# A sort by node: digits turned and spread by TensorE instead of by transfers, and attention's weights fetched earlier

### Which function is being tuned?

```python
edge_index = jnp.stack([src, dst])
x = _layernorm(x + _L0_gnn_ref(x, edge_index, ...), axis=-1)      # 4 rounds of messages
x = _layernorm(x + _L1_gnn_ref(x, edge_attr_64, edge_attr_9, ...), axis=-1)   # attention
x = _layernorm(x + _L2_gnn_ref(x, edge_index, edge_attr_16, ...), axis=-1)
x = _layernorm(x + _L3_gnn_ref(x, edge_index), axis=-1)
# in each: jax.ops.segment_sum(messages, dst, num_segments=n)
```

### Which lines change?

The rows in DRAM and their transfers go. In each turn a matmul turns the 8 low and 8 high digits of the columns to 16 rows in PSUM; VectorE multiplies them with a mask into `rows16`, 16 x 1,024; two pairs of matmuls with ones and with the low half of the ones spread them over all partitions, into PSUM, where the compares read them. The digits' compares read the iota from PSUM instead of SBUF. Attention's weights are loaded by ScalarE's and SyncE's queues behind the last layer's update; the keys by node are written out there as well, and the node rows go out before the nodes are transposed.

```diff
@@ -285,23 +283,28 @@
         kvb2 = tmp("kvb2", [3, OKV], BF16)
         kvb2w = split_work("kvb2w", OKV, tmp)
         hi8, lo8, node8, pos8 = bucket8, pos8, onesw8, rank8
-        node_bc = [hT[:, j * W * P:(j + 1) * W * P] for j in range(2)]
+        lo_bc, node_bc = PS[:, 6 * 512:8 * 512], PS[:, 0:2 * 512]
         oh_loT = hT[:, 2 * W * P:3 * W * P]
         sorting = ctx.enter_context(ExitStack())
 
         def ts(name, shape, dt=F32):
             return sorting.enter_context(nc.sbuf_tensor(name, shape, dt))
 
-        lot = ts("lot", [P, 7 * P], BF16)
-        nodet = ts("nodet", [P, 7 * P])
+        dig16 = ts("dig16", [P, EC8 // W, 2, W], BF16)
+        identb = ts("identb", [P, P], BF16)
+        mine16 = ts("mine16", [2 * W, W, P], BF16)
+        ones16 = ts("ones16", [2 * W, P], BF16)
+        low16 = ts("low16", [2 * W, P], BF16)
+        eighth = ts("eighth", [2 * W, 2])
+        rows16 = ts("rows16", [2 * W, W, P], BF16)
         oh_lo = [ts(f"oh_lo{j}", [P, W, P], BF16) for j in range(2)]
         oh_hi = [ts(f"oh_hi{j}", [P, W, NB], BF16) for j in range(2)]
-        lo_bc = [ts(f"lo_bc{j}", [P, W * P], BF16) for j in range(2)]
+        earlier = ts("earlier", [P, P])
         snap = [ts(f"snap{j}", [P, (W + 1) * NB]) for j in range(2)]
         nodec = ts("nodec", [P, W])
         ties = [ts(f"ties{j}", [P, W]) for j in range(2)]
         tied = ts("tied", [P, W, P], BF16)
-        earlier = ts("earlier", [P, P])
+        iota_ps = bank[2][:, 0:P]
         chosen = ts("chosen", [P, W, NB])
         nrank = ts("nrank", [P, W])
...
 
         def digits_of(k, s_):
             i, j = k.i(s_), k.buf(s_)
-            dve.tensor_tensor(oh_hi[j][:], node_iota[:, 0:NB].unsqueeze(1).broadcast_to([P, W, NB]),
+            dve.tensor_tensor(oh_hi[j][:], iota_ps[:, 0:NB].unsqueeze(1).broadcast_to([P, W, NB]),
                               hi8[:, bass.ds(i * W, W)].unsqueeze(2).broadcast_to([P, W, NB]), ALU.is_equal)
-            dve.tensor_tensor(oh_lo[j][:], node_iota[:].unsqueeze(1).broadcast_to([P, W, P]),
+            dve.tensor_tensor(oh_lo[j][:], iota_ps.unsqueeze(1).broadcast_to([P, W, P]),
                               lo8[:, bass.ds(i * W, W)].unsqueeze(2).broadcast_to([P, W, P]), ALU.is_equal).then_inc(digits.sem, 1)
 
         def columns_dve():
...
             dve.memset(node8[:, EC:EC8], float(NPAD))
+            dve.tensor_copy(iota_ps, node_iota[:])
             dve.tensor_scalar(earlier[:], node_iota[:], lane[:, 0:1], None, ALU.is_lt)
             step(dve.memset(oh_lo[0][:], 0.0))
...
-        def rows_pe():
-
-            pe.wait_ge(done.sem, done.n)
-            pe.nop(nofuse=True)
-            for lo, of in ((4, lo8), (6, node8)):
-                for h in range(0, EC8, P):
-                    w = min(P, EC8 - h)
-                    ins = pe.transpose(PS[0:w, lo * 512 + h:lo * 512 + h + P], of[:, h:h + w], ident[:])
...
-        def rows_sp():
-            sp.wait_ge(rows_kept.sem, rows_kept.n)
-            sp.nop(nofuse=True)
-            w = EC8 // P * P
-            for to, from_ in ((lorow, lot), (noderow, nodet)):
-                rows_out.at(sp.dma_start(to[0:w * P].rearrange("(h t p) -> t h p", t=P, p=P),
-                                         from_[:, 0:w].rearrange("t (h p) -> t h p", p=P)), 16)
-                rows_out.at(sp.dma_start(to[w * P:EC8 * P].rearrange("(t p) -> t p", p=P), from_[0:EC8 - w, w:w + P]), 16)
...
+            dve.tensor_copy(identb[:], ident[:])
+            dve.memset(ones16[:], 1.0)
+            step(dve.tensor_scalar(eighth[:, 0:1], lane[0:2 * W, :], float(W), None, ALU.is_lt))
+            step(dve.tensor_scalar(eighth[:, 1:2], eighth[:, 0:1], float(W), -float(W), ALU.mult, ALU.add))
+            step(dve.tensor_tensor(eighth[:, 1:2], eighth[:, 1:2], lane[0:2 * W, :], ALU.add))
+            dve.tensor_scalar(low16[:], ones[0:2 * W, :], eighth[:, 0:1], None, ALU.mult)
+            dve.tensor_copy(dig16[:, :, 0, :], lo8[:].rearrange("p (n t) -> p n t", t=W))
+            dve.tensor_scalar(dig16[:, :, 1, :], hi8[:].rearrange("p (n t) -> p n t", t=W), float(P), None, ALU.mult)
+            step(dve.tensor_scalar(mine16[:], node_iota[0:2 * W, 0:W].unsqueeze(2).broadcast_to([2 * W, W, P]),
+                                   eighth[:, 1:2], None, ALU.is_equal))
...
-        def places_sp():
+        def places_pe():
+
+
+            pe.wait_ge(done.sem, done.n)
+
             def turn(k):
                 if k.live(0):
-                    i, j = k.i(0), k.buf(0)
-                    if k.has(0, 2):
-                        sp.wait_ge(turned_lo.sem, turned_lo.n + i - 1)
-                        sp.nop(nofuse=True)
-                    sp.dma_start(lo_bc[j][:], lorow[bass.ds(i * (W * P), W * P)].partition_broadcast(P)).then_inc(lo_in[j].sem, 16)
-                    if k.has(0, 2):
-                        sp.wait_ge(tie_set.sem, tie_set.n + i - 1)
-                        sp.nop(nofuse=True)
-                    sp.dma_start(node_bc[j][:], noderow[bass.ds(i * (W * P), W * P)].partition_broadcast(P)).then_inc(node_in[j].sem, 16)
-            turns(sp, NT8, 2, 5, turn)
-
-        def places_pe():
-
-            pe.wait_ge(done.sem, done.n)
-
-            def turn(k):
+                    i = k.i(0)
+                    if k.has(0, 1):
+                        pe.wait_ge(masked.sem, masked.n + i)
+                    pe.nop(nofuse=True)
+                    pe.matmul(bank[3][0:2 * W, 0:P], dig16[:].rearrange("p n d t -> p (n d t)")[:, bass.ds(i * 2 * W, 2 * W)], identb[:],
+                              start=True, stop=True).then_inc(in_rows.sem, 1)
                 if k.live(2):
                     i, j = k.i(2), k.buf(2)
                     pe.wait_ge(snapped.sem, snapped.n + i + 1)
...
                         ins = pe.matmul(bank[4][:, (t + 1) * NB:(W + 1) * NB], oh_lo[j][:, t, :],
                                         oh_hi[j][:, t, :].unsqueeze(1).broadcast_to([P, W - t, NB]), start=False, stop=True, skip_group_check=True)
                     ins.then_inc(prefixed.sem, 1)
+                    pe.wait_ge(masked.sem, masked.n + i + 1)
+                    if k.has(1, 1):
+                        pe.wait_ge(turned_lo.sem, turned_lo.n + i)
+                        pe.wait_ge(tie_set.sem, tie_set.n + i)
+                    pe.nop(nofuse=True)
+                    for h in range(2):
+                        of = rows16[:].rearrange("k t e -> k (t e)")[:, h * 512:(h + 1) * 512]
+                        pe.matmul(lo_bc[:, h * 512:(h + 1) * 512], low16[:], of, start=True, stop=True)
+                        ins = pe.matmul(node_bc[:, h * 512:(h + 1) * 512], ones16[:], of, start=True, stop=True)
+                    ins.then_inc(spread.sem, 1)
             turns(pe, NT8, 2, 5, turn)
 
         def places_act():
...
 
         def places_dve():
             def turn(k):
+                if k.live(1):
+                    i = k.i(1)
+                    dve.wait_ge(in_rows.sem, in_rows.n + i + 1)
+                    if k.has(1, 1):
+                        dve.wait_ge(spread.sem, spread.n + i)
+                    dve.tensor_tensor(rows16[:], bank[3][0:2 * W, 0:P].unsqueeze(1).broadcast_to([2 * W, W, P]), mine16[:], ALU.mult).then_inc(masked.sem, 1)
                 if k.live(2):
                     i, j = k.i(2), k.buf(2)
                     dve.wait_ge(gathered.sem, gathered.n + i + 1)
...
                     digits_of(k, 0)
                 if k.live(1):
                     i, j = k.i(1), k.buf(1)
-                    dve.wait_ge(lo_in[j].sem, lo_in[j].n + k.uses(1) * 16)
+                    dve.wait_ge(spread.sem, spread.n + i + 1)
                     if k.has(1, 1):
                         dve.wait_ge(gathered.sem, gathered.n + i)
-                    dve.tensor_scalar(oh_loT[:], lo_bc[j][:], lane[:, 0:1], None, ALU.is_equal).then_inc(turned_lo.sem, 1)
+                    dve.tensor_scalar(oh_loT[:], lo_bc, lane[:, 0:1], None, ALU.is_equal).then_inc(turned_lo.sem, 1)
                     if k.has(1, 1):
                         dve.wait_ge(tie_set.sem, tie_set.n + i)
                     dve.tensor_copy(nodec[:], node8[:, bass.ds(i * W, W)]).then_inc(column_set.sem, 1)
                     dve.wait_ge(column_set.sem, column_set.n + i + 1)
-                    dve.wait_ge(node_in[j].sem, node_in[j].n + k.uses(1) * 16)
                     for t in range(W):
-                        ins = dve.scalar_tensor_tensor(tied[:, t, :], node_bc[j][:, t * P:(t + 1) * P], nodec[:, t:t + 1], earlier[:],
+                        ins = dve.scalar_tensor_tensor(tied[:, t, :], node_bc[:, t * P:(t + 1) * P], nodec[:, t:t + 1], earlier[:],
                                                        ALU.is_equal, ALU.mult, accum_out=ties[j][:, t:t + 1])
                     ins.then_inc(tie_set.sem, 1)
             turns(dve, NT8, 2, 5, turn)
 
         cleared, picked, tie_set, column_set = sig("part_added"), sig("silu2"), sig("second"), sig("pre_turned")
```

(116 more changed lines are left out.)

### What did one profiled run look like?

The page is one execution under the profiler, slowest core; times in us unless marked ns, Lnnn a source line. Parts: engine busy times, 40 slices in busy tenths (PEclk is TensorE's granted clock), DMA queues, the critical chain, the costliest instruction groups (busy, mean ns, idle before and its releaser), DMA issues. The chain is left out here.

```text
span 16823.8 us, 184073 instructions
## 1 busy us (share of the span) xinstructions
PE 9577.6 (57%) x46241; PEld 7530.3 (45%) x46242; DVE 5814.8 (35%) x14092; ACT 1422.5 (8%) x2535; POOL 8507.8 (51%) x8276
## 2 busy tenths in 40 slices
PE   2004611488566555645556667989898455566232
PEld 1004600244455455544445555666666354555232
DVE  7004600000333333323333334444444763333222
ACT  0000000133000100100010000000000000010000
POOL 5672077300666466456646654656565004554666
PEclk6555555688676676767766678999999556777555
DMA  1002311133111111111111115666666221111111
GB/s 46 12 14 70 101 44 30 62 118 105 51 40 40 45 40 40 34 51 39 39 36 40 40 35 136 177 172 177 172 178 165 67 67 41 42 43 37 24 22 23
DMA packets 818891, 1141.33 MB, mean 68 GB/s; under 512 B 245286, under 2 KB 442294, under 8 KB 817332
## 3 DMA queue, kind: packets, MB, share of 16 engines
q1 hardware_dynamic: 368706, 611.18, 12.6%
q0 software_dynamic: 277888, 340.47, 9.0%
q10 hardware_dynamic: 172146, 187.95, 3.4%
HBM read 939.74 MB, written 199.09 MB: 68 GB/s over the span
## 5 line engine op out<-in xcount | busy, mean ns | idle before, releaser
L1085 POOL DMA_INDIRECT gx_l<-xr,gi_l x4160 | 4255.9, 1023 | 5094.4 <-DVE gi_l L1169 3897.4
L1191 DVE TENSOR_TENSOR aggT_l<-aggT_l,psum 64x128 f32 x4160 | 1160.7, 279 | 3591.5 <-issue 1507.5
L1565 PE MATMUL psum<-cw,xa 128*128 128x256 f32 (+1 forms) x8320 | 2215.6, 409 | 68.2 <-issue 66.0
L1565 PEld LDWEIGHTS psum<-cw,xa 128*128 128x128 f32 (+1 forms) x8320 | 1500.5, 196 | 725.3 <-issue 579.6
L1242 PE MATMUL psum<-ptab,oht 128*128 x6656 | 1025.2, 308 | 548.7 <-issue 456.9
L1553 POOL DMA_INDIRECT wkv<-wtab,ei x832 | 880.0, 1058 | 887.4 <-issue 632.2
L718 POOL DMA_INDIRECT slots_d<-rows_d,row_d x806 | 819.3, 1016 | 927.6 <-DVE rows_d L731 638.5
L1242 PEld LDWEIGHTS psum<-ptab,oht 128*128 128x128 f32 x6656 | 968.6, 225 | 609.2 <-issue 608.3
L705 POOL DMA_INDIRECT slots_s<-rec_s,row_s x806 | 932.4, 1157 | 488.0 <-issue 488.0
L2123 POOL DMA_INDIRECT gx_l<-xr,gi_l x832 | 829.9, 998 | 468.0 <-issue 257.3
L1123 PE MATMUL psum<-b,onesb 3*128 3x512 bf16 x520 | 262.7, 505 | 1369.0 <-ACT h_l L1148 954.3
(11 more groups left out here) (340 smaller groups left out, 12560.1 us busy)
## 6 DMA issues: line engine op xcount, KB each, us to landing
shb<-shT SPq DMA_DIRECT2D x1872, 128.0 KB
kr<-keyrow_s SPq DMA_DIRECT2D x416, 256.0 KB
gx_l<-xr,gi_l POOLq DMA_INDIRECT x4992
wtab<-eo ACTq DMA_DIRECT2D x152, 512.0 KB
vtab<-kv ACTq DMA_DIRECT2D x208, 256.0 KB
v_in<-vtab SPq DMA_DIRECT2D x104, 512.0 KB, 3.2
hT<-noderow SPq DMA_DIRECT2D x101, 512.0 KB
kr<-keyrow_d SPq DMA_DIRECT2D x208, 128.0 KB
```

Of the source, the lines that this page charges most:

```text
L1085: pool.indirect_dma_start(gx[j][:, c_, :], None, xr, bass.IndirectOffsetOnAxis(ap=gi[j][:, c_:c_ + 1], axis=0)).then_inc(rows_in[j].sem, 16)
L1191: ins = dve.tensor_tensor(a, a, sums(j, h), ALU.add)
L1565: ins = pe.matmul(bank[2 + p][:, t % 2 * OKV:(t % 2 + 1) * OKV], xa[j][0:n_, c, t * P:(t + 1) * P], cw[0:n_, c, :], start=c == 0, stop=c = ...
```

### How fast was the old version?

| | |
|---|---|
| time, median of 3 runs | 16787.62 us (16751.88 to 16810.48) |
| profiled execution | 16825.62 us, span 16823.8 us |
| busy: PE, DVE, ACT, POOL | 9577.6, 5814.8, 1422.5, 8507.8 us |
| 155 to 320 us (`totals`): PE, DVE, POOL busy | 41.23, 158.11, 159.69 us |
| 320 to 1416 us (`places` beside the first scatter) | 94.09, 98.25, 767.77 us |
| 1422 to 2061 us (`places` alone) | 453.72, 459.17, 0.54 us |

### Did it help?

Run time went up by 3.3%.

The changed kernel took 17321.05 us (median of 8 runs, 17310.42 to 17384.14) against 16786.58 us: the ratio is 1.0326, 95% interval 1.0309 to 1.0342, so it is slower by 535 us. The profiled execution has a span of 17324.6 us against 16823.8 us.

A forecast was written before the change was run, and what follows sets the result against it. The prediction took the loop that places the edges to bound the start, its delay reaching the end in full: 16,788 + 475 (longer turns) - 25 (attention's weights), about 17,230 us, between 16,900 and 17,420 us.

The forecast's parts named there:

- The loop bounds the start: Loop that places the edges: GpSimd's second scatter (638.5 us idle) and edge factors wait for its rows; its delay reaches the end in full.
- The stall is not the transfers': Place loop beside GpSimd's scatters: TensorE is late, not the transfers; VectorE goes on 43.6 us after a 3.58 us gather starts.
- the rival: Place loop: stall belongs to the broadcasts, turns run beside the scatter, rows some 420 us earlier, about 16,350 us; faster 0.2.
- One TensorE record per scatter, whatever else moves: Beside GpSimd's scatters: TensorE gets through about one record per scatter instruction; new matmuls add ten records or so a turn.
- The length of the new chain: Place loop turn, from ties to compare from PSUM: 12.5 us with signals, 5.1 us more than 7.4 us.
- The number of turns and the ends around them: Place loop after the scatters: some ninety turns still run, as 86 did before; about 460 to 500 us added.
- Attention's weights: Weight loads before attention leave the path: issues and landing gave up to 26 us; 25 us taken off.

### Why was the prediction right, and what it sized wrongly?

The prediction was slower, about 17,230 us, between 16,900 and 17,420 us; the measured time is 17,321 us against 16,787 us.

**The main cause.** The loss lies in the time until the rows by node are known, which starts GpSimd's second scatter and the edge factors: 2629 us instead of 2061 us in the profiled executions, 568 us later. Two things make it. A turn of the place loop takes 12.52 us instead of 7.4 us, because TensorE turns the next digits ahead of the gather and for that waits 5.07 us per turn for VectorE's ties and masked product. And no turn runs beside the first scatter any more: the counting is now stalled until the scatter ends at 1281 us, takes 69 us more, and then all 101 turns follow, where before some 16 were already done. Both were tested. With that one matmul moved behind the spreading matmuls a turn took 8.76 us, the rows were known 375 us earlier, and the kernel took 1.011 of the time before instead of 1.033. With only the iota (the row of numbers that the digits are compared with) back in SBUF, the counting was not stalled, 14 turns ran beside the scatter, the rows were known 238 us earlier, and the kernel took 1.017 of the time before.

**The loop bounds the start (held).** It was argued that the delay of the place loop reaches the end in full. Rows known 568 us later, first gather of the first layer 582 us later, in the changed kernel; with the matmul moved, rows known 375 us earlier and a time shorter by 2.2% of the time before, about 366 us.

**The stall is not the transfers' (held).** The prediction read from the kernel before that TensorE, not the broadcast, was late beside the scatters. In the changed kernel nothing is broadcast by DMA, 1 GB/s moves, and a turn of the counting still takes about 22 us instead of 1.4 us. With the first scatter held back, the counting was over at 317 us. So the rival, rows some 420 us earlier without the broadcasts, had no ground.

**"One TensorE record per scatter, whatever else moves" (too broad).** A record is one matmul or one weight load in the trace. Where TensorE was stalled, the pace was near that: 16 records in a 22.4 us turn of the counting, 52 in a place turn of 72.8 us before, 62 in one of 86.8 us in the changed form, 1.40 us for each record in all three, with scatters mostly 1.28 us apart. But it does not hold beside every row of scatters. With the iota of the compares in SBUF, the compares hold each scatter up (1.11 us instead of 0.97 us), and the counting ran at 1.5 us a turn beside 109 scatters in 165 us, still 0.30 us apart. With each scatter waiting until the one before had landed, 1.96 us of pause in the place loop, neither loop was stalled, nor the edge factors, and the kernel took 16,419 us against 16,806 us, one run each. So the stall comes from the scatters, but what in a row of them holds TensorE stays open: neither the missing pause nor the pace explains all runs.

The Trainium skill, page "SBUF — State Buffer", section "Who interferes with whom", says that PE never waits on anyone and that two SBUF inputs of VectorE contend with a GpSimd instruction that reads SBUF. On the second the trace agrees: one scatter lasted 143.28 us in the kernel before, beside compares with two SBUF inputs, and in the changed kernel, with one input in PSUM, none of the first 806 lasted over 1.21 us. On the first, if it is read beyond SBUF's ports, the runs decide otherwise: TensorE waited 22 us a turn beside the scatters and 1 us without them.

**The length of the new chain (held).** It was summed from rows of the kernel before, the spread as an estimate: ties 2.3 us, masked product 1.2, gather 3.6, prefix 1.9, spread 1.8, compare 1.2, and signals, 12.5 us. Measured 12.52 us. The spread's four matmuls came at 0.40 to 0.43 us each, at a granted clock of 0.50 (1.2 GHz), as in the kernel before.

**The number of turns and the ends around them (mis-sized).** About ninety turns, each 5.1 us longer, were counted behind the scatter, 475 us. There were 101, the counting left 69 us behind the scatter, and the scatter's end came 141 us earlier: 101 x 12.52 + 69 + about 14 = 1348 us after the scatter instead of 639 us, less 141, is the 568 us. So this term was short by 93 us, about the whole distance from the forecast to the measured time.

**Attention's weights (held).** 25 us were taken off; from the start of the last layer's last update to attention's first gather it is 65 us instead of 91 us, 26 us less.

**What is left.** 568 us less 26 us are 542 us; the medians differ by 535 us, the two profiled executions by 501 us. The profiled execution of the kernel before, 16,826 us, lies 39 us above its median. In these two executions the layers between took 5831 us instead of 5883 us. That is not shown to be a gain of the change: on another chip the same layers took 5972 us in the kernel before with only the iota in PSUM, and 5949 to 5977 us in three forms of the changed kernel.

The iota in PSUM did by itself what the changed kernel shows in its counting: in the kernel before it moved the counting's end from 319 to 1353 us and cost 0.3% (1.0029). With it no scatter is held up by the compares, and beside scatters that are not held up TensorE is stalled in the counting.

### What carries over to other kernels?

Before transfers are taken out of a loop that crawls, read who signals late: here VectorE and ScalarE waited for TensorE beside a row of indirect DMAs, and the transfers were innocent. A stage put into a software pipeline should not stand in an engine's order ahead of work that was ready before it; one matmul's place was worth 3.8 us of 12.5 us a turn. And when TensorE has critical work beside a long row of indirect DMAs on GpSimd, it is worth trying a wait for each landing: here it gave 16,419 us against 16,806 us, in one run each, though why it helps is open.

### What did the runs show of the hardware that was not expected?

- TensorE, beside GpSimd's scatters of 0.97 us, 0.30 us apart, took about 1.40 us for each matmul or weight load; with a wait for each landing it ran at full pace. The counting took 1174 us in the first case and 141 us in the second.
- The stall sets in late. In the changed kernel the scatters start about 1.28 us apart from 157 us on; the first turns of the counting still take 1.4 us, the next 9.8 us, and then about 22 us. Why, no run shows. VectorE's first compare in three turns that follow each other:

```profile
177.60 0.36 DVE L483 TENSOR_TENSOR oh_hi<-psum,bucket 128x200 bf16<-128x200 f32 x1
...
187.41 0.37 DVE L483 TENSOR_TENSOR oh_hi<-psum,bucket 128x200 bf16<-128x200 f32 x1 [8.31 <-remote]
...
209.32 0.37 DVE L483 TENSOR_TENSOR oh_hi<-psum,bucket 128x200 bf16<-128x200 f32 x1 [20.41 <-remote]
```

- TensorE fell behind beside gathers, too. In a graph layer of the changed kernel POOL issues 13 gathers without a break from 10543.8 to 10560.0 us, and TensorE, busy 9.96 of 10.2 us just before, does 16 matmuls and 3.44 us of work. But just before gathers were 0.30 us apart as well, and the DMA share was 0.17 there against 0.74 here; whether this is the same stall is not shown.

```profile
10533.60:10543.80 10.20, 9.96 (x71) 8.74 (x69) 5.59 (x14) 1.20 (x2) 8.05 (x7) 0.87 0.17 50
10543.80:10560.00 16.20, 3.44 (x16) 3.25 (x16) 1.74 (x5) 0.60 (x1) 12.53 (x13) 0.58 0.74 36
```

```profile
10541.26 0.95 POOL L1072 DMA_INDIRECT gx_l<-xr,gi_l  x1 [0.30 <-issue]
10542.51 1.00 POOL L1072 DMA_INDIRECT gx_l<-xr,gi_l  x1 [0.30 <-issue]
```

- Compares with two inputs in SBUF shut one scatter out for 143.28 us in the kernel before; beside the same compares, in the run of the changed kernel with only the iota back in SBUF, no scatter of the counting took over 1.95 us. Which of the two happens, no run settles.
